# First pass of a sorted-graph sum: a chunk's row bounds and steps loaded over 64 partitions instead of multiplied out

## The diff under test

The bounds and steps are kept as one fp32 table (before: bf16 bounds, and steps as a bf16 high and low part). Before the first chunk the table is stored to memory with four DMAs, with a wait for them; every chunk then has one more load on SyncE's queue, 2 x 64 partitions x 832 bytes, into one of two buffers, and VectorE reads it there. The four matmuls of a chunk in `rank`, the copy of the steps out of PSUM by ScalarE (`bounds_of`) and VectorE's `take_side` once a turn are gone.

```diff
-        side = sb("side", [TURNS, 2, P], bf16)
-        turn_side = sb("turn_side", [TURNS, 2, P], bf16)
...
-        bounds = sb("bounds", [TURNS, TILES, 2, IDS], bf16)
-        step_low = sb("step_low", [TURNS, TILES, IDS], bf16)
+        bounds = sb("bounds", [TURNS, TILES, 2, IDS], fp32)
+        bound_in = [sb(f"bound_in{b}", [P, QS, 2, IDS], fp32) for b in range(2)]
...
+        bounds_dram = nc.dram_tensor("bounds_dram", [2 * TURNS, 2, QS, 2 * IDS], fp32, kind="Internal").ap()
...
+            def load_bounds(turn, b, n):
+                c = turn * 2 + b
+                until(sp, taken_ready, c - 1)
+                rows = bounds_dram[bass.ds(c, 1), :, :, :].rearrange("c h q i -> h c (q i)").broadcast_to(
+                    [2, SIDE, 2 * QS * IDS])
+                sp.dma_start(bound_in[b][:, :, :, :].rearrange("p q s i -> p (q s i)"), rows
+                             ).then_inc(bound_landed[b], 16)
+
             def load(turn, b, n):
                 load_attr(turn, b, n)
+                load_bounds(turn, b, n)
                 load_run(turn, b, n)
...
+            sp.wait_ge(bounds_ready, 1)
+            sp.wait_ge(first_kept, 2)
+            kept = bounds[:, :, :, :].rearrange("g (c q h) s i -> g c h q (s i)", c=2, h=2)
+            for b in range(2):
+                for h in range(2):
+                    sp.dma_start(bounds_dram.rearrange("(g c) h q i -> g c h q i", c=2)[:, b, h, :, :],
+                                 kept[:, b, h, :, :]).then_inc(bounds_stored, 16)
+            sp.wait_ge(bounds_stored, 64)
+            load_bounds(0, 0, P)
+            load_bounds(0, 1, P)
...
-            def bounds_of(turn, b, n):
-                c = turn * 2 + b
-                act.wait_ge(dest_ready, c + 1)
-                until(act, taken_ready, c)
-                nc.scalar.copy(steps[:, :, :], ps_dest[:, :, 1, :]).then_inc(steps_kept, 1)
...
-            nc.vector.tensor_copy(step_f[:, :, 0:1], to_dest[:, :, 0:1])
-            link(nc.vector.tensor_tensor(step_f[:, :, 1:IDS], to_dest[:, :, 1:IDS], to_dest[:, :, 0:BUCKETS],
-                                         ALU.subtract))
-            link(nc.vector.tensor_copy(bounds[:, :, 1, :], step_f))
-            nc.vector.tensor_tensor(step_low[:, :, :], step_f, bounds[:, :, 1, :], ALU.subtract
-                                    ).then_inc(bounds_ready, 1)
+            nc.vector.tensor_copy(bounds[:, :, 1, 0:1], to_dest[:, :, 0:1])
+            nc.vector.tensor_tensor(bounds[:, :, 1, 1:IDS], to_dest[:, :, 1:IDS], to_dest[:, :, 0:BUCKETS],
+                                    ALU.subtract).then_inc(bounds_ready, 1)
...
-            def take_side(turn):
-                nc.vector.tensor_scalar(turn_side[:, :, :].rearrange("g h m -> g (h m)"),
-                                        side[:, :, :].rearrange("g h m -> g (h m)"),
-                                        ident[0:TURNS, bass.ds(turn, 1)], None, ALU.mult).then_inc(side_ready, 1)
...
-                vec.wait_ge(steps_kept, c + 1)
-                nc.vector.scalar_tensor_tensor(taken[:, :, :], ps_dest[:, :, 0, :],
-                                               row_no[:, 0:1], steps[:, :, :],
-                                               ALU.is_le, ALU.mult).then_inc(taken_ready, 1)
-                if b == 1 and not (isinstance(turn, int) and turn == TURNS - 1):
-                    take_side(turn + 1)
+                vec.wait_ge(bound_landed[b], 16 * (turn + 1))
+                nc.vector.scalar_tensor_tensor(taken[:, :, :], bound_in[b][:, :, 0, :], row_no[:, 0:1],
+                                               bound_in[b][:, :, 1, :], ALU.is_le, ALU.mult
+                                               ).then_inc(taken_ready, 1)
...
-                until(pe, taken_ready, c)
                 until(pe, hits_ready, c)
                 pe.nop(nofuse=True)
                 nc.tensor.matmul(ps_rank, sooner[:, :], hot[:, bass.ds(c, 1), :, :].rearrange("p c b j -> p (c b) j"),
                                  start=True, stop=False)
                 nc.tensor.matmul(ps_rank, ident_b[0:TURNS, bass.ds(turn, 1)].broadcast_to([TURNS, P]),
                                  first3[:, b, :, :], start=False, stop=True).then_inc(rank_ready, 1)
-                pe.wait_ge(side_ready, turn + 1)
-                pe.nop(nofuse=True)
-                if isinstance(c, int) and c == 0:
-                    pe.wait_ge(bounds_ready, 1)
-                    pe.wait_ge(first_kept, 2)
-                    pe.nop(nofuse=True)
-                low_by_half = step_low[:, b * CHUNK_J:(b + 1) * CHUNK_J, :].rearrange("g (q h) i -> g h q i", h=2)
-                by_half = bounds[:, b * CHUNK_J:(b + 1) * CHUNK_J, :, :].rearrange("g (q h) s i -> g h q (s i)", h=2)
-                for h in range(2):
-                    nc.tensor.matmul(ps_dest.rearrange("p q s i -> p q (s i)"), turn_side[:, h, :],
-                                     by_half[:, h, :, :], start=h == 0, stop=False)
-                    last = nc.tensor.matmul(ps_dest[:, :, 1, :], turn_side[:, h, :], low_by_half[:, h, :, :],
-                                            start=False, stop=h == 1)
-                last.then_inc(dest_ready, 1)
```

More of the change, by code:

```diff
@@ L136, in gnn_kernel @@
                                for i in range(3))
-        step_f = picks[0:TURNS, 2 * W_TMP:2 * W_TMP + TILES * IDS].rearrange("g (t i) -> g t i", i=IDS)
-        steps = sb("steps", [P, QS, IDS], fp32)
         taken = sb("taken", [P, QS, IDS], fp32)
@@ L198, in gnn_kernel @@
         ps_rank = ps[:, 6, 0:BUCKETS * CHUNK_J].rearrange("p (b j) -> p b j", j=CHUNK_J)
-        ps_dest = ps[:, 7, 0:2 * QS * IDS].rearrange("p (q s i) -> p q s i", q=QS, s=2)
         ps_sum = [ps[:, 2 * b:2 * b + 2, 0:HML] for b in range(2)]
@@ L235, in gnn_kernel @@
         bounds_ready = sem("bounds_ready")
+        bounds_stored = sem("bounds_stored")
+        bound_landed = [sem(f"bound_landed{b}") for b in range(2)]
         ln_centred = sem("ln_centred")
@@ L250, in gnn_kernel @@
         rank_ready = sem("rank_ready")
-        dest_ready = sem("dest_ready")
-        side_ready = sem("side_ready")
         hits_ready = sem("hits_ready")
@@ L255, in gnn_kernel @@
         pick_ready = sem("pick_ready")
-        steps_kept = sem("steps_kept")
         taken_ready = sem("taken_ready")
@@ L486, in _ @@
             nc.gpsimd.memset(mask1[:, :, :], 1.0)
-            nc.gpsimd.memset(side[:, :, :], 0.0)
             nc.gpsimd.memset(mask2[:, :, :], 1.0)
@@ L507, in _ @@
             nc.gpsimd.memset(mask1[:, :, 0:1], 0.0)
-            for h in range(2):
-                nc.gpsimd.memset(side[:, h, h * SIDE:(h + 1) * SIDE], 1.0)
             nc.gpsimd.memset(mask2[:, :, 0:1], 0.0)
@@ L651, in keep @@
                         with_next(turn, b, high)
-                    if q == 1:
-                        with_next(turn, b, bounds_of)
                     if q == 2:
@@ L662, in _ @@
             middle(0, 0, P)
-            bounds_of(0, 0, P)
             chunks(act, keep)
@@ L864, in _ @@
             vec.wait_ge(consts, 3)
-            take_side(0)
             chunks(vec, prepare, add_bias)
```

## The computation

```python
_o = jnp.argsort(dst, stable=True); src = src[_o]; dst = dst[_o]
...
edge_index_t = jnp.stack([src, dst], axis=1)
h = jnp.maximum(_layernorm(x, axis=-1), 0.0)
...
gathered = bond_features[edges_neighbor[:, 1]]
concated = jnp.concatenate([gathered, edges_sph_features], axis=-1)
aggregated = jax.ops.segment_sum(concated, edges_neighbor[:, 0], num_segments=N_BONDS)
return aggregated @ kernel + bias
...
x = x + that
```

## Where the time went without the edit

| | |
|---|---|
| median of three runs | 1965.33 us (1958.1 to 1969.74) |
| the profiled execution | 1965.77 us, span 1964.0 us |
| TensorE busy (matmul / weight load) | 1497.5 us / 1439.9 us |
| VectorE, GpSimd, ScalarE busy | 1529.9 us, 1184.2 us, 1027.2 us |
| chain of waits, by engine | TensorE 75%, issue 20%, VectorE 2%, the rest 3% |
| DMA moved | 213.43 MB, mean 109 GB/s |

### Its profile

One profiled execution on the slowest core, in us unless ns is written; L12 is line 12 of the kernel. 1 busy time (PEld: TensorE's weight loads), 2 busy tenths in 40 slices (PEclk: granted clock), 3 DMA queues, 4 the chain that ended last, 5 costly groups with the idle time before them and its releaser, 6 DMA issues.

```text
span 1964.0 us, 50326 instructions
## 1 busy us (share of the span) xinstructions
PE 1497.5 (76%) x14699; PEld 1439.9 (73%) x14699; DVE 1529.9 (78%) x2150; ACT 1027.2 (52%) x2554; POOL 1184.2 (60%) x901
## 2 busy tenths in 40 slices
PE   1688989998998999999999999466555655565566
PEld 1588989888898888888998988456555655565555
DVE  5777767676767677776777777599999999999997
ACT  2266666666666666666666666333333333333232
POOL 2077767776777777777777676445545455445544
PEclk9899999999999999999999999688888888888878
DMA  9133334333333333333433333321222222221220
GB/s 263 40 102 121 114 110 122 113 115 109 120 118 115 110 115 119 116 120 113 122 115 122 113 120 110 143 108 67 98 108 107 81 83 108 107 99 65 108 107 4
DMA packets 95403, 213.43 MB, mean 109 GB/s; under 512 B 31938, under 2 KB 50734, under 8 KB 91864
## 3 DMA queue, kind: packets, MB, share of 16 engines
q1 hardware_dynamic: 53976, 131.61, 21.4%
q0 software_dynamic: 37632, 78.32, 11.3%
q10 hardware_dynamic: 3778, 3.27, 0.7%
HBM read 124.16 MB, written 88.97 MB: 109 GB/s over the span
## 4 chain that ended last, share of the span: by engine, by line
PE 75%; issue 20%; DVE 2%; DMA 1%; ACTq 1%; ACT 0%; POOL 0%; DVEq 0%; SPq 0%
PE ps L1069 28%; PE ps L1088 21%; PE ps L1057 20%; PE ps L1038 2%; PE ps L1040 1%; PE ps L1027 1%; PE ps L1025 1%; DVE shared L744 1%; ACTq L593 1%; DMA xpart<-in_x_dram 1%; DMA shared<-bins 0%; PE ps L975 0%; PE ps L999 0%; POOL shared L549 0%; DVE shared L895 0%
## 5 line engine op out<-in xcount | busy, mean ns | idle before, releaser
L539 POOL DMA_INDIRECT bins<-turn_t,to_row x784 | 824.4, 1052 | 350.7 <-ACT turn_t L659 196.5
L1069 PE MATMUL ps<-w_rows,turn_t 128*128 128x65 f32 x4704 | 593.7, 277 | 103.7 <-issue 103.7
L1069 PEld LDWEIGHTS ps<-w_rows,turn_t 128*128 128x128 f32 x4704 | 561.2, 193 | 124.4 <-issue 123.8
L1088 PE MATMUL ps<-shared 128*128 128x192 bf16 x3900 | 409.8, 276 | 293.6 <-issue 276.5
L1088 PEld LDWEIGHTS ps<-shared 128*128 128x128 bf16 x3900 | 383.9, 111 | 319.4 <-issue 308.3
L549 POOL TENSOR_TENSOR shared<-shared 128x1664 bf16<-128x1664 f32 x75 | 346.9, 4626 | 358.6 <-ACT shared L673 358.6
L649 ACT COPY turn_t<-ps 128x354 f32<-128x354 f32 x784 | 363.9, 464 | 141.4 <-PE ps L1057 141.0
L1057 PE MATMUL ps<-picks,z 128*128 128x177 bf16 x4704 | 429.4, 248 | 0.6 <-issue 0.6
L1057 PEld LDWEIGHTS ps<-picks,z 128*128 128x128 bf16 x4704 | 393.0, 99 | 2.4 <-issue 1.2
L895 DVE TENSOR_TENSOR shared<-iota_node,keys 128x6656 bf16<-128x6656 bf16 x75 | 338.5, 4514 | 52.3 <-ACT keys L679 52.3
L659 ACT COPY turn_t<-ps 128x195 f32<-128x195 f32 x784 | 240.1, 338 | 224.5 <-PE ps L1069 222.8
(11 more groups left out here) (131 smaller groups left out, 880.0 us busy)
## 6 DMA issues: line engine op xcount, KB each, us to landing
shared<-bins SPq DMA_DIRECT2D x25, 2535.0 KB, 9.1
attr_in<-in_edge_attr_dram SPq DMA_DIRECT2D x195, 256.0 KB
bins<-turn_t,to_row POOLq DMA_INDIRECT x784, 2.7
bins<-zeros SPq DMA_DIRECT2D x25, 292.5 KB, 13.7
w_rows<-hw_dram SPq DMA_DIRECT2D x196, 15.8 KB
xpart<-in_x_dram ACTq DMA_DIRECT2D x1, 1400.0 KB
out_dram<-xpart SPq DMA_DIRECT2D x25, 56.0 KB
hw_dram<-shared SPq DMA_DIRECT2D x1, 1280.0 KB, 4.5
```

The costliest lines, as they stand in the source:

```text
L539: nc.gpsimd.indirect_dma_start(out=bins[:, :], out_offset=bass.IndirectOffsetOnAxis(ap=to_row[b][:, q:q + 1], axis=0), in_=y[b][q], in_off ...
L1069: last = nc.tensor.matmul(ps_y[q][:, k * EDGE_W:(k + 1) * EDGE_W], zt[q][:, k, :], w_rows[b][:, :], start=True, stop=True)
L1088: last = nc.tensor.matmul(ps_sum[b][:, h, :], node_hot[k][:, u // 2, h * P:(h + 1) * P, u % 2], hml[k][:, u, :], start=k == 0 and u == 0, ...
```

## On the chip

The kernel now needs 6.6% more time.

The kernel takes 2093.23 us (median; 2083.39 to 2096.0), against 1961.71 us (1957.01 to 1969.74) for the kernel before on the same chip: a ratio of 1.0657, with a 95% interval of 1.0604 to 1.071. That is 131 us slower.

What follows compares the result with a forecast made beforehand. No engine was taken as full; TensorE's chain from products through `rank` to picks and VectorE's waits for scatter landings set the pace. 1965 - 39 saved + 6 for the start = 1932 us, range 1905 to 1966 us.

Steps and rivals of the forecast that it cites:

- No engine is full: First pass, 196 chunks: no engine was taken to be full at GpSimd's period of 5.85 us a chunk.
- the four matmuls take 0.26 us a chunk: TensorE, between products and picks: the four bound matmuls take 0.26 us a chunk, 51 us over 196 chunks.
- Half of the 0.39 us a chunk: First pass: of matmuls' 0.26 us and ScalarE's step copy's 0.13 us, about 0.20 us a chunk is saved, 39 us.
- The start costs 6 us: Before the first chunk: four stores and a load, together put at 6 us, partly beside other work.
- The new load is issued a chunk ahead: Each chunk's load of bounds: issued a chunk ahead, it should not be waited for.
- The strongest way to the other side: Shared DMA engines: 128 extra pieces delay scatters' landing, 0.3 us a chunk, some 2020 us; slower by over 0.5%: 0.09.

## Review

### Why the prediction was wrong

The main cause of the 131 us is the new load of the bounds, and of it that its 128 pieces fall on only two of the sixteen DMA engines, because the slowest dimension of its source is 2 (the halves). The same load, unread, added to the unchanged kernel cost 122 us (1964.62 to 2086.29 us). Cut in two so that all sixteen engines take part it cost 39 us. As one load in which each partition reads bytes of its own, it cost nothing on sixteen engines (ratio 0.9974, 0.9948 to 0.9999) and 193 us on two (1958.87 to 2152.02 us). On two engines it occupies each for 2.7 us of a chunk of some 6 us. A scatter has sixteen completions, and the last two come late: from the 14th to the 16th passed 0.06 us before and 0.56 us after, in the median. VectorE waits for the scatters to land in nearly every chunk, 213.4 us in the pass before and 358.7 us after. What VectorE prepares afterwards releases ScalarE's copies, and those release TensorE. There the delay arrives in two parts: with the unread load alone TensorE was idle 0.71 us a chunk instead of 0.51, and busy 5.75 us instead of 5.33 with the same matmuls, at a granted clock of 0.91 instead of 0.98.

Step by step:

- *No engine is full, and the four matmuls take 0.26 us a chunk between products and picks.* Their place in TensorE's order was read rightly; what they cost there was not measured apart. But in the kernel before TensorE was near full, busy 821 of the 900 us between 300 and 1200 us, so that a lower clock costs time at once.
- *Half of the 0.39 us a chunk that the matmuls and ScalarE's copy of the steps take comes home, 39 us.* Mis-sized. With both out and no load at all the pass was 27 us shorter in the profiles, about 18 us by the medians with the later start taken off. Part of the difference is likely TensorE's clock, a term that the sum did not have: without the matmuls it was 0.95 between 300 and 1200 us, with them 0.97. And with the load spread over sixteen engines, putting four unread matmuls back raised the granted clock from about 0.90 to between 0.92 and 0.97 and took the kernel from 2030.19 to 1999.59 us. The Trainium skill, page "TensorE: Matmul & The Clock Gate", part 1, puts it as "the default state is throttled, and activity releases the throttle"; the two runs agree with that. How the part of the 39 us that was not reached divides into clock and other waits was not measured.
- *The start costs 6 us.* It cost 7.6 us: the first picks began at 101.6 instead of 94.0 us.
- *The new load is issued a chunk ahead and should not be waited for.* This is the step that failed. It is true that no chunk but the first waited for its bounds. But the sum gave the load the price zero because nobody waits for it, while its cost falls on the scatters that share its engines: 122 us for this load alone.
- *The strongest way to the other side: the 128 pieces delay the scatters' landing by 0.3 us a chunk, some 2020 us, with 9% for any slower outcome.* That the landing is delayed was right. But it is not the 128 pieces as such, which cost nothing on sixteen engines with bytes of their own; the prediction did not ask on how many engines they fall, though the load's slowest dimension, 2, stood in the diff. Its size was twice that: the pass grew by 0.61 us a chunk with the saving already in it. The 0.3 us rested on no row, and with the 6 us of the start its sum is 1965 + 59 + 6 = 2030 us.

### What to carry to other kernels

A transfer that nobody waits for is not free: ask which engines its pieces fall on, and what else must pass through them before something that is waited for. Look at the slowest dimension of each side of a load, since one over halves or pairs may run on two engines, and check it by the small packets on the page. Before taking work off TensorE where it has idle gaps, allow for a lower granted clock, which can take back part of the gain.

### What the runs showed of the hardware

- A load on two of sixteen engines makes the last two completions of other, all-engine transfers late: from the 14th to the 16th completion of a scatter passed 0.06 us without it and 0.62 us with it (medians), at an otherwise equal kernel.
- Repeated reads from sixteen engines, as two loads of 64 pieces, were slower than one load of distinct ones: 69 ns a piece in the mean against 46 ns, and 1.97 us against 0.73 us from first to last piece. The slow pieces lie mostly in the half that starts last (79 ns, against 57 in the first), so whether repeating, the second load or both cost the time stays open. On two engines repeated reads were not slow (41 ns).
- On two engines, distinct bytes were worse than repeated ones: 2152.02 us (ratio 1.1024) against 2086.29 us (1.0633), pieces of 48 against 41 ns, and 0.78 against 0.62 us from a scatter's 14th to its 16th completion. Why the time differs by so much stays open.
- Adding four matmuls a chunk whose result nobody reads made a kernel faster by some 30 us, at a granted clock of 0.92 to 0.97 instead of 0.90 to 0.91.
